# One comparison of a weight chunk on VectorE, split into a halving and a plain bf16 comparison

## The chip, the cores and the metric

The kernel runs on all 8 cores of one Trainium2 chip. Each core computes one of the 8 sequences of the batch; the weights are the same on every core, and each core prepares them for itself. The time is that of the slowest core in device microseconds. Engines are called PE (TensorE), DVE (VectorE), ACT (ScalarE), POOL (GpSimd) and SP (SyncE) as in the profile.

## The reference

A pre-norm transformer block on `x` of shape (8, 512, 256):

```
x = x + attention(layernorm(x))      # 32 heads of 8, softmax, a relative position bias
x = x + ffn(layernorm(x))            # gate_up 256 -> 2 x 1024, silu(gate) * up, rms_norm, proj 1024 -> 256
```

The two weights of the second half are quantised to three values in groups of 64 before they are used. That is the part the change touches:

```
w     = w_fp32.astype(bfloat16)
w_g   = w.reshape(-1, 64)
scale = clip(mean(abs(w_g), axis=-1), 1e-08)
q     = clip(round(w_g / scale), -1, 1)       # 0 where |w| <= scale / 2, else the sign of w
w_hat = (q * scale).reshape(w.shape)
return w + (w_hat - w)                        # in bf16
```

So whether a weight becomes 0 is one comparison of its magnitude with half the scale of its group.

## The kernel before, in words

The program of a core has three stages. First it normalises `x`, projects queries, keys and values and splits queries and keys into bf16 parts. Then comes the attention, in 16 units (`u`, two heads each). Last come the output projection, the second norm and the feed-forward layer.

In a unit, PE computes 8 tiles of scores (L894, 128 queries by 512 keys), each into one of three PSUM banks that are used in turn. DVE adds the position bias to each tile and takes the row maximum (L807, an operation with an accumulator read behind it, 8 of them a unit), and that frees the bank for the next score matmul (`bank_free`). POOL splits the 8 maxima of a unit into bf16 parts (L770 to L773), PE transposes them (L899), and they come back as rows of the query operand. With these PE computes the shifted scores transposed (L913, and the near bias L922), ACT takes the exponential (L847), and PE multiplies by the values (L943). PE's instructions stand in one order that is written out ahead of time (`TENSOR_ORDER`), so a score matmul that waits for a bank holds back everything behind it.

The quantisation of the feed-forward weights runs in pieces inside these units. The weights come in 12 chunks `b` of 128 x 512. Chunk `b` is taken up in unit `3 + b`, between the second and the third score tile (`SUM_AT = {(3 + b, 2): b}`). On the way of a chunk:

- ACT writes magnitudes and signs in bf16 (`magnitudes`), one unit earlier.
- PE sums the magnitudes over groups of 64 (`group_sums`, L311) into one of the three score banks.
- DVE makes the scale from that bank (`scales`, L318), then the comparison (`over_half`, L323), both before the unit's third tile.
- POOL does four operations on 128 x 512 elements: two in `difference` (L328, L329) and two in `signed` (L333, L334). In its order they stand behind the split of that unit's maxima, so they run at the beginning of the next unit, one behind the other, each waiting for the one before. Behind some of them stands the issue of a weight transfer (L416).

All twelve results must be there before the feed-forward layer starts (`hat_ready`).

Of the kernel before, what the change touches and what calls it, by code (L numbers as in the profile page):

```python
# [5 lines left out]
BF16 = mybir.dt.bfloat16  # L6
F16 = mybir.dt.float16
ALU = mybir.AluOpType
# [4 lines left out]
P = 128  # L13
# [27 lines left out]
WB = 512  # L41
# [4 lines left out]
MAG_BUFS = 3  # L46
# [135 lines left out]
def build(nc, x, wqk_t, wv_t, wo_t, rel_x, w_gu, w_p, fixed, out):  # L182
    with ExitStack() as ctx:
# [37 lines left out]
        d["parts_out"] = [sem(f"parts_out{a}") for a in range(4)]  # L221
        d["raw_in"] = [sem(f"raw_in{n}") for n in range(RAWS)]
        quantise = quantisation(nc, d, sb, sem)
        projections = project_qkv(nc, d, sb, sem, x, wqk_t, wv_t, wo_t, rel_x, w_gu, w_p, fixed)
        for name in ("sync_later", "load_raw", "load_wo", "low_parts", "project_half", "head", "rest_of", "late_rows"):
# [52 lines left out]
def quantisation(nc, d, sb, sem):  # L278


    ps, w_raw = d["ps"], d["w_raw"]
    w_abs = sb("w_abs", [P, MAG_BUFS, WB], BF16)
    w_sgn = sb("w_sgn", [P, MAG_BUFS, WB], BF16)
    w_scale = sb("w_scale", [P, 2, WB], BF16)
    w_over = sb("w_over", [P, 2, WB], BF16)
    w_dif = sb("w_dif", [P, WB], BF16)
    signs_ready = sem("signs_ready")
    sums_done = sem("sums_done")
    scale_ready = d["scale_ready"] = sem("scale_ready")
    over_ready = sem("over_ready")  # L290
    hat_ready = d["hat_ready"] = sem("hat_ready")

    def result(b):

        if b < GU_STEPS:
            block = WB * (b // RAW_STEPS)
            return d["w_guT"][:, b % RAW_STEPS, block:block + WB]
        first = (b - GU_STEPS) * WB // D
        return d["w_pT"][:, first:first + WB // D, :].rearrange("p j o -> p (j o)")

    def magnitudes(act, b):
        act.wait_ge(d["raw_in"][b // RAW_STEPS], 16)

        if b >= MAG_BUFS:
            act.wait_ge(hat_ready, b - MAG_BUFS + 1)
        nc.scalar.activation(w_abs[:, b % MAG_BUFS], w_raw[:, b], ACT.Abs).then_inc(signs_ready, 1)
        nc.scalar.activation(w_sgn[:, b % MAG_BUFS], w_raw[:, b], ACT.Sign).then_inc(signs_ready, 1)

    def group_sums(pe, b, bank):
        pe.wait_ge(signs_ready, 2 * b + 1)  # L310
        nc.tensor.matmul(ps[:, bank, :], d["grp_ones"][:], w_abs[:, b % MAG_BUFS], start=True, stop=True  # L311
                         ).then_inc(sums_done, 1)

    def scales(dve, b, bank):
        dve.wait_ge(sums_done, b + 1)
        if b >= 2:
            dve.wait_ge(hat_ready, b - 1)
        nc.vector.tensor_scalar(w_scale[:, b % 2], ps[:, bank, :], 1.0 / QG, 1e-8, ALU.mult, ALU.max  # L318
                                ).then_inc(scale_ready, 1)

    def over_half(dve, b):
        dve.wait_ge(scale_ready, b + 1)
        nc.vector.scalar_tensor_tensor(out=w_over[:, b % 2], in0=w_scale[:, b % 2], scalar=0.5 + 2.0 ** -9,  # L323
                                       in1=w_abs[:, b % MAG_BUFS], op0=ALU.mult, op1=ALU.is_lt).then_inc(over_ready, 1)

    def difference(chain, b):
        chain.eng.wait_ge(over_ready, b + 1)
        chain.link(nc.gpsimd.tensor_tensor(w_dif[:], w_scale[:, b % 2], w_abs[:, b % MAG_BUFS], ALU.subtract))  # L328
        chain.link(nc.gpsimd.tensor_tensor(w_dif[:], w_abs[:, b % MAG_BUFS], w_dif[:], ALU.add))  # L329

    def signed(chain, b):
        chain.eng.wait_ge(signs_ready, 2 * b + 2)
        chain.link(nc.gpsimd.tensor_tensor(w_dif[:], w_dif[:], w_over[:, b % 2], ALU.mult))  # L333
        nc.gpsimd.tensor_tensor(result(b), w_dif[:], w_sgn[:, b % MAG_BUFS], ALU.mult).then_inc(hat_ready, 1)  # L334

    return {"magnitudes": magnitudes, "group_sums": group_sums, "scales": scales, "over_half": over_half,
            "difference": difference, "signed": signed}

# [1025 lines left out]
```

## Time and profile before

| | |
|---|---|
| time, median of 3 runs | 212.52 us (212.05 to 223.49) |
| the profiled execution's time | 212.4 us |
| its span, on the slowest core (core 3) | 210.7 us |
| spans of the other cores | 202.9 to 207.4 us |
| PE busy | 188.2 us, 89% |
| DVE busy | 149.1 us, 71% |
| ACT busy | 109.5 us, 52% |
| POOL busy | 106.5 us, 51% |

The span runs from the first to the last instruction of a core; what lies around it in the profiled execution is 212.4 - 210.7 = 1.7 us. A busy share is an average over three stages with different limits; the attention, in which the changed operation lies, runs from about 21 to about 167 us of the span. A matmul's end is modelled in the records, so PE's share is not a measure of how near it is to its peak.

### The profile page before, as it was taken

What the parts mean: (1) busy time and instruction counts of PE and PEld (TensorE: products, weight loads), DVE (VectorE), ACT (ScalarE), POOL (GpSimd) and SP (SyncE); (2) the same over time, 40 slices, a digit from 0 to 9 for tenths busy, and PEclk for the clock granted to TensorE, in tenths of its full rate; (3) what the DMA queues carried; (4) which work ended last, traced back from release to release, by engine and by line L of the source; (5) the groups of instructions that cost most, each with busy time, mean ns of one, the idle gap of its engine ahead of it and who ended that gap; (6) DMA issues with size and microseconds to landing.
All of it is one profiled execution on the core that took longest, in us unless ns stands there. A gap on an engine that the chain in (4) does not pass through costs nothing.

```text
span 210.7 us, 3962 instructions; the slowest of 8 cores (202.9 to 210.7 us)
## 1 busy us (share of the span) xinstructions
PE 188.2 (89%) x1387; PEld 80.1 (38%) x1387; DVE 149.1 (71%) x392; ACT 109.5 (52%) x173; POOL 106.5 (51%) x175
## 2 busy tenths in 40 slices
PE   4989589998898997998998988999998887999993
PEld 2734234332232222222222322222222265888882
DVE  2759926999888889889579888667950889423321
ACT  3134112557668558747277668536877634453340
POOL 5613623353769869948826866681900012343441
PEclk9999958999999999998599999589999999999999
DMA  5664337058541561510401211001002000000101
GB/s 133 184 132 107 96 96 216 18 131 266 182 100 53 153 193 47 175 65 9 132 3 50 90 53 50 29 2 51 26 7 77 0 0 0 3 0 0 53 2 50
DMA packets 9309, 15.99 MB, mean 76 GB/s; under 512 B 1568, under 2 KB 5961, under 8 KB 9289
## 3 DMA queue, kind: packets, MB, share of 16 engines
q1 hardware_dynamic: 7913, 12.03, 18.7%
q0 software_dynamic: 944, 3.41, 6.0%
q10 hardware_dynamic: 432, 0.30, 0.5%
q8 instruction: 11, 0.18, 0.4%
q14 instruction: 9, 0.07, 0.1%
HBM read 10.85 MB, written 3.93 MB: 70 GB/s over the span
## 4 chain that ended last, share of the span: by engine, by line
PE 61%; DVE 27%; issue 4%; ACT 3%; POOL 2%; DMA 1%; POOLq 0%; DVEq 0%; ACTq 0%
DVE ps L807 13%; PE ps L943 12%; PE ps L894 11%; PE ps L913 8%; PE ps L1251 7%; PE ps L1264 6%; DVE w_over L323 5%; PE ps L922 5%; PE ps L679 3%; DVE w_scale L318 3%; PE ps L654 2%; DVE row_max L807 2%; ACT probs L847 1%; DMA rel_sb<-in_rel_x 1%; PE ps L934 1%
## 5 line engine op out<-in xcount | busy, mean ns | idle before, releaser
L807 DVE CUSTOM_DVE_ANT_0 ps<-ps,toep 128x512 f32<-128x512 f32 x128 | 85.8, 711 | 18.3 <-PE ps L894 17.6
L847 ACT ACTIVATE probs<-ps 128x1024 f32<-128x1024 f32 x64 | 65.3, 1023 | 44.2 <-PE ps L922 43.8
L894 PE MATMUL ps<-k_op,q_op 72*128 72x512 bf16 x120 | 48.4, 406 | 7.1 <-DVE row_max L807 7.0
L913 PE MATMUL ps<-q_op,k_op 123*128 123x512 bf16 x128 | 40.4, 398 | 0.4 <-ACT probs L847 0.4
L943 PE MATMUL ps<-probs,v_st 128*16 128x512 f32 x256 | 35.5, 622 | 0.6 <-ACT probs L847 0.6
L894 PEld LDWEIGHTS ps<-k_op,q_op 72*128 72x128 bf16 x120 | 11.7, 99 | 47.4 <-DVE row_max L807 28.0
L770 POOL CAST max_parts<-row_max 128x8 bf16<-128x8 f32 x16 | 3.5, 216 | 36.8 <-DVE row_max L807 36.8
L922 PE MATMUL ps<-near_t,hot 96*32 96x160 bf16 (+2 forms) x512 | 21.1, 238 | 0.0
L807 DVE DVE_READ_ACCUMULATOR2_ANT row_max<- 128x1 f32 x128 | 17.8, 139 | 0.0
L1123 DVE TENSOR_TENSOR probs<-probs,ps 128x256 f32<-128x256 f32 x16 | 6.7, 420 | 15.3 <-PE ps L1251 12.1
L922 PEld LDWEIGHTS ps<-near_t,hot 96*32 96x32 bf16 x512 | 7.9, 95 | 25.3 <-issue 25.3
L1251 PE MATMUL ps<-xnT,w_guT 128*128 128x256 f16 x128 | 16.4, 273 | 0.7 <-ACT xnT L1174 0.7
L913 PEld LDWEIGHTS ps<-q_op,k_op 123*128 123x128 bf16 x128 | 11.4, 101 | 14.1 <-issue 5.3
L1264 PE MATMUL ps<-w_pT,probs 128*128 128x256 f32 x64 | 16.7, 383 | 0.0
L329 POOL TENSOR_TENSOR w_dif<-w_abs,w_dif 128x512 bf16<-128x512 bf16 x12 | 15.5, 1290 | 0.9
L333 POOL TENSOR_TENSOR w_dif<-w_dif,w_over 128x512 bf16<-128x512 bf16 x12 | 15.1, 1262 | 0.9
L1069 POOL TENSOR_TENSOR probs<-probs 128x256 f32<-128x256 f32 x12 | 8.7, 726 | 13.1 <-ACT probs L1192 13.1
L1181 ACT ACTIVATE probs<-ps 128x256 f32<-128x256 f32 x16 | 6.1, 384 | 15.5 <-PE ps L1251 15.5
L1050 POOL TENSOR_TENSOR rstd<-var_eps,consts 128x1 f32<-128x1 f32 x4 | 2.4, 606 | 23.0 <-DVE var_eps L1102 23.0
L1251 PEld LDWEIGHTS ps<-xnT,w_guT 128*128 128x128 bf16 x128 | 12.4, 98 | 3.8 <-ACT xnT L1174 0.8
L328 POOL TENSOR_TENSOR w_dif<-w_scale,w_abs 128x512 bf16<-128x512 bf16 x12 | 13.8, 1153 | 0.0
L1081 DVE RECIPROCAL sums_T<-sums_T 96x128 f32<-96x128 f32 (+1 forms) x5 | 7.1, 1424 | 8.1 <-DMA sums_T<-ctx_scr 8.1
(125 smaller groups left out, 242.8 us busy)
## 6 DMA issues: line engine op xcount, KB each, us to landing
q_op<-parts_scr SPq DMA_DIRECT2D x8, 288.0 KB
k_op<-parts_scr SPq DMA_DIRECT2D x24, 96.0 KB
w_raw<-in_w_gu POOLq DMA_DIRECT2D x4, 512.0 KB, 6.1
ctx_scr<-ctx_sb SPq DMA_DIRECT2D x7, 256.0 KB, 2.0
parts_scr<-split SPq DMA_DIRECT2D x12, 128.0 KB, 3.7
w_raw<-in_w_p POOLq DMA_DIRECT2D x2, 512.0 KB, 6.4
wqk<-in_wqk_t SPq DMA_DIRECT2D x2, 384.0 KB, 6.9
x_sb<-in_x SPq DMA_DIRECT2D x2, 256.0 KB, 3.9
```

Of the source, the lines that this page charges most:

```text
L323: nc.vector.scalar_tensor_tensor(out=w_over[:, b % 2], in0=w_scale[:, b % 2], scalar=0.5 + 2.0 ** -9, in1=w_abs[:, b % MAG_BUFS], op0=ALU. ...
L328: chain.link(nc.gpsimd.tensor_tensor(w_dif[:], w_scale[:, b % 2], w_abs[:, b % MAG_BUFS], ALU.subtract))
L329: chain.link(nc.gpsimd.tensor_tensor(w_dif[:], w_abs[:, b % MAG_BUFS], w_dif[:], ALU.add))
L333: chain.link(nc.gpsimd.tensor_tensor(w_dif[:], w_dif[:], w_over[:, b % 2], ALU.mult))
L807: nc.vector.tensor_tensor_reduce(out=ps[:, bank, :], in0=ps[:, bank, :], in1=toep[:, P * qt:P * qt + S][:, ::-1], scale=1.0, scalar=-3.0e3 ...
L847: nc.scalar.activation(probs[:, T * pair + kt], ps[:, bank:bank + 2, :], ACT.Exp).then_inc(exp_done, 1)
L894: nc.tensor.matmul(ps[:, bank_of("tile", u, i), :], q_op[0:QK_ROWS, head, P * qt:P * qt + P], k_op[0:QK_ROWS, head, :], start=True, stop=T ...
L913: last = nc.tensor.matmul(ps[:, shift_bank(u, kt) + s, :], k_op[0:ALL_ROWS, head, P * kt:P * kt + P], q_op[0:ALL_ROWS, head, :], start=Tru ...
L922: last = nc.tensor.matmul(ps[32 * j:32 * j + 32, shift_bank(u, kt) + s, lo:hi], hot[:], near_t[:, off:off + hi - lo], start=False, stop=Tr ...
L943: last = nc.tensor.matmul(ps[32 * h:32 * h + VW, CTX_BANK, :], v_st[:, kt, GH * g + h, :], probs[:, T * (h // 2) + kt, h % 2, :], start=(k ...
L1251: last = nc.tensor.matmul(ps[:, banks[n % 2], 0:HALF_S], w_guT[:, i % C, first:first + P], x_T[:, i, cols], start=(i == 0), stop=(i == 2 * ...
L1264: last = nc.tensor.matmul(ps[:, DOWN[half][v], 0:D], hidden_T[n % 3][:, P * v:P * v + P], w_pT[:, j, :], start=(j == 0), stop=(j == NF - 1 ...
```

## The change

One instruction of DVE becomes two, with a semaphore between them, and there is one more 128 x 512 bf16 buffer. Before, `over_half` computed `scale * (0.5 + 2**-9) < |w|` in one `scalar_tensor_tensor`. Now a `tensor_scalar` writes `scale * 0.5` to `w_half`, and a `tensor_tensor` compares `w_half < |w|`. Inputs and outputs are bf16 in all three. The factor is 0.5 in place of 0.501953125. Nothing else is changed; PE, ACT, POOL and SP have the same instructions in the same order, and no instruction of DVE is moved past another.

```diff
@@ -283,10 +283,12 @@
     w_over = sb("w_over", [P, 2, WB], BF16)
+    w_half = sb("w_half", [P, WB], BF16)
     w_dif = sb("w_dif", [P, WB], BF16)
     signs_ready = sem("signs_ready")
     sums_done = sem("sums_done")
     scale_ready = d["scale_ready"] = sem("scale_ready")
+    half_ready = sem("half_ready")
     over_ready = sem("over_ready")
@@ -320,8 +322,10 @@
     def over_half(dve, b):
         dve.wait_ge(scale_ready, b + 1)
-        nc.vector.scalar_tensor_tensor(out=w_over[:, b % 2], in0=w_scale[:, b % 2], scalar=0.5 + 2.0 ** -9,
-                                       in1=w_abs[:, b % MAG_BUFS], op0=ALU.mult, op1=ALU.is_lt).then_inc(over_ready, 1)
+        nc.vector.tensor_scalar(w_half[:], w_scale[:, b % 2], 0.5, None, ALU.mult).then_inc(half_ready, 1)
+        dve.wait_ge(half_ready, b + 1)
+        nc.vector.tensor_tensor(w_over[:, b % 2], w_half[:], w_abs[:, b % MAG_BUFS], ALU.is_lt
+                                ).then_inc(over_ready, 1)
```

## Rows read from the trace of the kernel before

**Rows 1.** Spans and clocks: core, span, mean granted TensorE clock.

```profile
core 0: 206.5 us, clock 0.979
...
core 2: 202.9 us, clock 0.999
core 3: 210.7 us, clock 0.951
```

**Rows 2.** Chain of waits, core 3, pieces with L323: start us, us, what.

```profile
47.74 1.38 DVE w_over L323
...
129.86 0.74 DVE w_over L323
```

**Rows 3.** The same pieces of the chain on core 0.

```profile
46.51 1.39 DVE w_over L323
...
135.03 1.43 DVE w_over L323
```

**Rows 4.** Chain of waits on core 3, around one comparison.

```profile
71.39 0.56 DVE w_scale L318
71.94 0.02 issue
71.97 1.30 DVE w_over L323
73.27 0.61 DVE ps L807
73.88 0.06 DVE row_max L807
73.94 0.59 DVE ps L807
74.53 0.07 DVE row_max L807
74.60 0.05 issue
74.65 0.39 PE ps L894
```

**Rows 5.** Timeline of core 3, DVE: start us, us, engine, line, operation, output<-input.

```profile
71.25 0.69 DVE L318 TENSOR_SCALAR w_scale<-ps 128x512 bf16<-128x512 f32 x1
71.97 1.30 DVE L323 SCALAR_TENSOR_TENSOR w_over<-w_scale,w_abs 128x512 bf16<-128x512 bf16 x1
```

**Rows 6.** Timeline of core 3, POOL, the same stretch.

```profile
70.18 0.20 POOL L773 TENSOR_TENSOR max_parts<-max_rest,max_parts 128x8 bf16<-128x8 f32 x1
70.34 1.15 POOL L328 TENSOR_TENSOR w_dif<-w_scale,w_abs 128x512 bf16<-128x512 bf16 x1
71.57 1.16 POOL L329 TENSOR_TENSOR w_dif<-w_abs,w_dif 128x512 bf16<-128x512 bf16 x1
72.80 1.48 POOL L333 TENSOR_TENSOR w_dif<-w_dif,w_over 128x512 bf16<-128x512 bf16 x1
74.36 1.15 POOL L334 TENSOR_TENSOR w_guT<-w_dif,w_sgn 128x512 bf16<-128x512 bf16 x1
```

**Rows 7.** Timeline of core 3, DVE and then POOL, a comparison that began later.

```profile
63.85 0.81 DVE L323 SCALAR_TENSOR_TENSOR w_over<-w_scale,w_abs 128x512 bf16<-128x512 bf16 x1
...
62.97 1.15 POOL L328 TENSOR_TENSOR w_dif<-w_scale,w_abs 128x512 bf16<-128x512 bf16 x1
64.19 1.49 POOL L329 TENSOR_TENSOR w_dif<-w_abs,w_dif 128x512 bf16<-128x512 bf16 x1
```

**Rows 8.** Timeline of core 3, DVE and then POOL, the first chunk.

```profile
47.74 1.38 DVE L323 SCALAR_TENSOR_TENSOR w_over<-w_scale,w_abs 128x512 bf16<-128x512 bf16 x1
...
47.41 1.15 POOL L528 TENSOR_TENSOR split<-rest,split 128x512 bf16<-128x512 f32 x1
48.51 0.72 POOL L416 DMA_DIRECT2D w_raw<-in_w_gu  x1
```

**Rows 9.** All instructions of L323 on core 3: shortest, median, longest in ns.

```profile
L323 DVE SCALAR_TENSOR_TENSOR w_over<-w_scale,w_abs x12: 697/817/1503, 47.7 to 139.9; 128x512 bf16<-128x512 bf16 x12
```

**Rows 10.** Groups of DVE instructions by shape, core 3: busy us, mean ns, idle before.

```profile
L323 DVE SCALAR_TENSOR_TENSOR w_over<-w_scale,w_abs 128x512 bf16<-128x512 bf16 x12 | 12.2, 1021 | 0.4
L1114 DVE TENSOR_TENSOR x_hl<-ys,x_hl 128x256 f16<-128x256 f32 x4 | 1.7, 426 | 0.1
L606 DVE COPY k_op<-key_row 64x2048 bf16<-64x2048 bf16 x2 | 1.4, 692 | 0.0
L1113 DVE CAST x_hl<-ys 128x256 f16<-128x256 f32 x4 | 1.2, 294 | 0.1
L589 DVE TENSOR_SCALAR probs<-probs,fixed_sb 128x512 bf16<-128x512 f32 x2 | 1.0, 487 | 0.1
L590 DVE TENSOR_TENSOR first_q<-probs 128x512 bf16<-128x512 f32 x1 | 0.7, 693 | 0.0
L1082 DVE TENSOR_TENSOR cT<-cT,sums_T 128x512 f32<-128x512 f32 x1 | 0.7, 691 | 0.0
```

**Rows 11.** Waits on core 3: engine, line, waited for, us in total, times, longest.

```profile
POOL max_parts L770 <- DVE row_max L807: 36.8, 14, 6.6
PEld ps L894 <- DVE row_max L807: 28.0, 38, 1.7
DVE ps L807 <- PE ps L894: 17.6, 28, 1.8
```

## Prediction, made before the changed kernel was run

> **What bounds the kernel now.** I read the spans first. The slowest core, core 3, takes 210.7 us at a granted clock of 0.951; core 2 takes 202.9 us at 0.999 [rows 1]. The time to forecast is core 3's. Next the chain of waits: is the changed line on it? On core 3 ten of the 12 comparisons are whole pieces of it, the first and last in [rows 2]; on core 0 all 12 are [rows 3]. [Rows 4] shows why. DVE makes the scale, the comparison and two tiles without a gap, and only then the next score matmul has its bank. PE's order is fixed, so later DVE work here is a later everything. The waits agree: PE's weight loads for L894 waited 28.0 us for a row maximum, DVE waited 17.6 us for L894 [rows 11]. The two hold each other up, and a delay on either passes on.
>
> Then the line itself. One comparison takes 1021 ns in the mean [rows 10] but 697 at the least and 1503 at the most [rows 9], for the same shape. The timelines explain the spread. In [rows 5, 6] the comparison begins at 71.97 while POOL's L329 is running until 71.57 + 1.16 = 72.73, and it ends at 73.27, 0.54 us behind that end. In [rows 7] POOL's L328 ends at 64.12 and the comparison at 64.66: 0.54 again. In [rows 8] L528 ends at 48.56, the comparison at 49.12, 0.56 behind. So the comparison doesn't stream while a POOL operation on two tensors runs; it starts when that ends. The next POOL operation pays in turn: L333 takes 1.48 us in place of 1.15, L329 1.49 [rows 6, 7]. This is an exclusive turn, not sharing. POOL works through its four operations at the start of each unit, which is where DVE's comparison of the next chunk lies.
>
> **The change, part by part.** It takes away one instruction and adds two per chunk, 12 times, and a semaphore. I need three things: how long each lasts alone, when each gets its turn against POOL, and what of that is on the chain.
>
> *Alone.* A 256-element tensor_tensor takes 426 ns, a 512-element one 691 [rows 10]: 265 ns for 256 steps, 1.04 ns a step and about 0.16 us fixed. The old comparison at its least, 697, is one element a step. The cast of 256 f32 elements at 294 ns is 128 steps by that measure, and the copy of 2048 bf16 elements at 692 is 512 steps: two and four elements a step.
>
> The halving (one bf16 input, one bf16 output, like the copy) I take at four a step: 128 steps, 0.29 us. Bounds: 0.29 (the cast) and 0.49 (L589, tensor_scalar from f32, with a scalar read from a tensor) [rows 10]; if it had no fast form, 0.69. The bf16 tensor_tensor isn't in the trace. Bounds: 0.43 (two a step, as many steps as L1114) and 0.69 (L1082, L590) [rows 10]. I take 0.43, since its two 16-bit inputs leave it as close to the 16-bit copy as to the f32 rows; the other end goes into the range. The semaphore between costs what it costs between L318 and L323: 71.25 + 0.69 to 71.97, 0.03 us [rows 5]. So alone it is 0.29 + 0.03 + 0.43 = 0.75 against 0.70, near nothing.
>
> *Against POOL.* Let X be the POOL operation that is running when the halving begins (L329 in [rows 6]) and count from its end. Now: comparison done at +0.54, which is 512 steps. After: the halving gets its turn at X's end, as the comparison did, and is done at +0.14 (128 steps). The tensor_tensor begins at +0.17. But X's successor Y (L333) begins at 72.80, which is +0.07 [rows 6], ahead of the tensor_tensor. Nothing holds the turn for DVE between its two instructions. Y alone lasts 1.16 and ends at +1.23. Then the tensor_tensor streams its 256 steps and ends at +1.23 + 0.27 = +1.50. Against +0.54 that is **0.96 us later per chunk**. It holds whichever operation X is, as long as a Y stands behind it.
>
> The close point is who asks first. A POOL tensor_tensor of 8 elements takes 0.20 us [rows 6], so Y asks for its turn 0.20 or less behind its start, between +0.07 and +0.27. The tensor_tensor has 0.16 us fixed before and behind its stream, so it asks between +0.17 and +0.33. Y is likelier first. The Trainium skill's page SBUF — State Buffer, section "SBUF: two separate sides", has the shared port pair as an exclusive lock, held for the whole instruction by whichever starts first; it counts a DVE operation in a two-port mode or with two SBUF inputs. The 0.54 in three rows agrees with it, and by it Y is first. Against the change speaks also its page VectorE: DVE Perf Modes, section "Rules for kernel authors", by which one should minimise the number of chained DVE operations; by the duration alone that would be the 0.05 us above.
>
> *The first chunk.* Its Y is the issue of a transfer (L416), begun before X's end and done at 49.23, +0.67 [rows 8]. If that doesn't hold DVE up, the new pair ends at 0.17 + 0.43 = +0.60, 0.04 to 0.06 later than now; if it does, at +0.67 + 0.27 = +0.94, 0.4 later. I take 0.2.
>
> *POOL.* Y no longer waits 0.33 for a comparison; the operation behind it waits up to 0.27 less its own start. POOL is as fast or slightly faster, and it stood waiting 36.8 us for row maxima [rows 11], so I cost this at nothing; the cover would have to shrink by tens of us to matter.
>
> *The sum on core 3.* Nine later chunks on the chain by 0.96 is 8.6, with the first 8.8. If the two that are off the chain come onto it, 11 x 0.96 + 0.2 = 10.8. The slack of those two isn't known beyond nothing to 0.96 each, so I take the middle, 9.8. **212.4 + 9.8 = 222.2 us**; the median of the runs, 212.52, is as good as the profiled execution's own. Ends of this case: low, seven of the nine passed on, 7 x 0.96 + 0.2 = 6.9, 219.3; high, all eleven and a tensor_tensor at one element a step, 10.8 + 11 x 0.27 = 13.8, 226.2, and 0.8 on top for the clock, which sets cores apart by up to 7.8 us now [rows 1]: 227.
>
> **The rivals.**
>
> *The tensor_tensor is first* (it asks at once, or POOL is slow to ask). Then each chunk costs 0.17 + 0.43 - 0.54 = 0.06 us: 12 x 0.06 = 0.7, **213.1 us**. It decides if Y asks later than about +0.2. For it: the windows above overlap. Against: L333 ended at 74.28, 1.01 behind the comparison's end, and 504 elements of POOL cost 1.155 - 0.20 = 0.955, so POOL was streaming at most 0.05 us after DVE let go; it waits at the door. [...] Chance 0.26.
>
> *Faster: the halving is done under X.* If the halving needs no turn, it is over 0.29 behind its start, and the tensor_tensor stands waiting at X's end with half the steps: done at +0.27 in place of +0.54, 0.27 saved. That needs X to run 0.45 us or more past the start, as in [rows 5, 6] (0.76), and not in [rows 7] (0.27). With all 12 it is 3.2 us, **209.2 us**. Against: the halving is just the kind of instruction that runs four a step like the copy, and gets that only with more than one port's reads. Chance 0.06.
>
> *The change doesn't do what it says:* neither instruction has a fast form. The halving ends at +0.54, Y at +1.55 (as now), the tensor_tensor at +2.09: 1.55 x 11 = 17, **229.5 us**. The copy's 692 ns [rows 10] speaks against. Chance 0.04.
>
> *Absorbed:* DVE's later comparison uses up its own 17.6 us of waiting for L894 [rows 11], and 1 to 5 us are left, about **215.5 us**. [Rows 2, 3] speak against, since the pieces are whole. Chance 0.06. My forecast has 0.58.
>
> **How the numbers follow.** Within 2% (208.3 to 216.7, about what a measurement here can tell from no change): the second case 0.25, half of the absorbed, 0.03, and half of the faster one, 0.03: 0.31. Slower: 0.58 + 0.04 + 0.03 and 0.01 of the second, if its tensor_tensor runs at one element a step: 0.66. Faster by over 2% needs 0.35 saved in every chunk, more than any term gives; the other half of the faster case, 0.03, is for that. The forecast's own range is 219.3 to 227 and holds some 0.5; the range that reaches to the second case is 212.7 to 227, and leaves out the faster case, the 229.5 and tails, about 0.19.
>
> **What would show it.** In the profile after: w_half near 0.14 us behind X's end in its stretch; POOL's Y no longer 1.48 but about 1.16; the tensor_tensor 1.2 to 1.4 us long and ending 0.27 behind Y's end; PE's wait for row maxima up by some 9 us from 28.0. If instead the tensor_tensors last 0.43 and Y is 1.3 or more, the second case holds. If they end 0.54 behind Y, bf16 comparison runs at one element a step. If the pieces lengthen and the span doesn't, the chain reading was wrong.

## The result, and the profile after

| | before | after |
|---|---|---|
| time, median | 212.62 us (4 runs) | 229.78 us (4 runs, 229.10 to 230.64) |
| ratio, 95% interval | | 1.095 (1.081 to 1.109): slower |
| profiled execution, time and slowest span | 212.4, 210.7 us (core 3) | 230.64, 228.9 us (core 2) |
| DVE busy, POOL busy on that core | 149.1, 106.5 us | 158.5, 103.3 us |

The kernel became 17.2 us slower. The forecast was slower at 222.2 us, in a range up to 227, so it fell short by 7.6 us and its range missed. The direction was right, the size wasn't. In some executions of any kernel the cores of one die have a lower clock and the time is longer (one of the four before, at 223.49 us, and five of the six of the kernel with the 0.94 us pause below, which has no ratio for that reason), and the ratios leave them out.

Spans and clocks of the changed kernel, to be read beside [rows 1]. No core is faster than 221.4 us, and none has a clock above 0.95:

```profile
core 0: 224.2 us, clock 0.934
core 1: 227.7 us, clock 0.909
core 2: 228.9 us, clock 0.900
core 3: 223.3 us, clock 0.929
...
core 7: 221.4 us, clock 0.949
```

The timeline of core 2 after, one chunk, DVE first and POOL behind it. It answers to [rows 5, 6]:

```profile
85.08 0.42 DVE L325 TENSOR_SCALAR w_half<-w_scale 128x512 bf16<-128x512 bf16 x1
85.53 1.33 DVE L327 TENSOR_TENSOR w_over<-w_half,w_abs 128x512 bf16<-128x512 bf16 x1
86.78 0.69 DVE L811 CUSTOM_DVE_ANT_0 ps<-ps,toep 128x512 f32<-128x512 f32 x1
...
84.19 1.15 POOL L332 TENSOR_TENSOR w_dif<-w_scale,w_abs 128x512 bf16<-128x512 bf16 x1
85.42 1.15 POOL L333 TENSOR_TENSOR w_dif<-w_abs,w_dif 128x512 bf16<-128x512 bf16 x1
86.66 1.21 POOL L337 TENSOR_TENSOR w_dif<-w_dif,w_over 128x512 bf16<-128x512 bf16 x1
```

Read it from the end of L332, 84.19 + 1.15 = 85.34. The halving ends at 85.50, 0.16 behind. L333 begins at 85.42, before the halving has even ended, and runs its 1.15 us untouched to 86.57. The tensor_tensor, begun at 85.53, ends at 86.86, 0.29 behind L333's end: 1.52 behind L332's. The forecast's places were +0.14, +0.07, +1.23 and +1.50.

All instructions of the two lines on core 2, shortest, median and longest in ns, and the instructions of L333 (POOL's second operation, L329 before):

```profile
L325 DVE TENSOR_SCALAR w_half<-w_scale x12: 293/380/978, 47.7 to 156.1; 128x512 bf16<-128x512 bf16 x12
L327 DVE TENSOR_TENSOR w_over<-w_half,w_abs x12: 426/1328/1334, 48.7 to 156.5; 128x512 bf16<-128x512 bf16 x12
L333 POOL TENSOR_TENSOR w_dif<-w_abs,w_dif x12: 1147/1152/1157, 55.6 to 165.5; 128x512 bf16<-128x512 bf16 x12
```

The shortest values are the two instructions alone: 293 ns, four elements a step, and 426 ns, two a step, just as taken. The tensor_tensor was short once in 12, in the first chunk; the other eleven took 1.29 to 1.33, and each ended 1.51 or 1.52 behind the end of the POOL operation that was running when its halving began. POOL's L333 is never stretched any more. All eleven are pieces of the chain of waits of this core, the first and the last of them being:

```profile
56.96 1.33 DVE w_over L327
...
156.46 1.33 DVE w_over L327
```

The waits of the slowest core after, beside [rows 11]. PE's loads waited 32.0 us for a row maximum in place of 28.0, and PE's matmuls of that line 14.2 in place of 7.0 (the page before, line L894); ACT waited 60.9 us for PE in place of 43.8:

```profile
ACT probs L851 <- PE ps L926: 60.9, 54, 3.0
...
PEld ps L898 <- DVE row_max L811: 32.0, 36, 2.3
...
DVE ps L811 <- PE ps L898: 24.8, 35, 2.0
...
PE ps L898 <- DVE row_max L811: 14.2, 12, 2.2
```

And then this, which the forecast hadn't. Busy time and granted clock (the third number from the end) of core 2 after, in two stretches that follow each other around that same chunk:

```profile
84.00:87.60 3.60, 1.37 (x18) 0.48 (x15) 3.53 (x8) 3.11 (x5) 3.41 (x4) 1.00 0.01 2
87.60:94.00 6.40, 6.40 (x34) 1.52 (x35) 3.53 (x10) 2.05 (x2) 3.46 (x8) 0.51 0.48 148
```

In the first stretch PE is busy for 1.37 of 3.60 us, since it waits for DVE, and the clock is at 2.4 GHz. In the second the granted clock is 0.51, which is the lower of the two levels, 1.2 GHz, and PE is busy all the time: now it is PE that is late. The pages' 40 slices of the span say the same for the whole attention, where a 9 is a mean clock of 0.9 or more and a lower digit a slice with more time at the lower level. Core 3 before, and core 2 after:

```profile
PEclk9999958999999999998599999589999999999999
PEclk9999769999985996799599769958999988999998
```

How much is that? In a profiled execution there are eight cores with the same program and different mean clocks. A straight line through the eight spans over the eight clocks gives 162 us per unit of clock before, and 202.5 us at clock 1; after, 153 us per unit and 213.6 us at clock 1. So the difference with the clock always at its upper level is an estimated **11.1 us**, and the rest goes with the clock: on the slowest core (1 - 0.951) x 162 = 7.9 us before and (1 - 0.900) x 153 = 15.3 us after, **7.4 us** more. Together 18.5, against 18.2 between the two slowest spans. The second line is drawn far beyond its points, which end at 0.949; the scatter of both leaves some 1.4 us of doubt in the 11.1 and in the 7.4.

### The profile page after: what moved, and what is told of

Same layout as the page of the kernel before. It is cut to its first block, busy times and chain, and to the rows that moved or that the text cites. A ratio compares the mean times of both kernels' runs of the same rounds, so it can differ in the third digit from the quotient of the medians.

```text
span 228.9 us, 3974 instructions; the slowest of 8 cores (221.4 to 228.9 us)
## 1 busy us (share of the span) xinstructions
PE 199.2 (87%) x1387; PEld 82.5 (36%) x1387; DVE 158.5 (69%) x404; ACT 109.5 (48%) x173; POOL 103.3 (45%) x175
## 4 chain that ended last, share of the span: by engine, by line
PE 60%; DVE 28%; issue 4%; ACT 3%; POOL 2%; DMA 1%; POOLq 0%; DVEq 0%; ACTq 0%
DVE ps L811 12%; PE ps L898 11%; PE ps L947 11%; PE ps L917 8%; DVE w_over L327 7%; PE ps L1255 6%; PE ps L1268 5%; PE ps L926 5%; DVE w_scale L320 3%; PE ps L683 3%; DVE w_half L325 3%; PE ps L1233 2%; PE ps L658 2%; DVE row_max L811 2%; ACT probs L851 1%
## 5 line engine op out<-in xcount | busy, mean ns | idle before, releaser
L851 ACT ACTIVATE probs<-ps 128x1024 f32<-128x1024 f32 x64 | 65.2, 1022 | 61.2 <-PE ps L926 60.9
L898 PE MATMUL ps<-k_op,q_op 72*128 72x512 bf16 x120 | 51.8, 434 | 14.4 <-DVE row_max L811 14.2
L917 PE MATMUL ps<-q_op,k_op 123*128 123x512 bf16 x128 | 43.5, 425 | 0.4 <-ACT probs L851 0.4
L947 PE MATMUL ps<-probs,v_st 128*16 128x512 f32 x256 | 38.2, 666 | 0.6 <-ACT probs L851 0.6
L898 PEld LDWEIGHTS ps<-k_op,q_op 72*128 72x128 bf16 x120 | 12.2, 103 | 59.1 <-DVE row_max L811 32.0
L774 POOL CAST max_parts<-row_max 128x8 bf16<-128x8 f32 x16 | 3.4, 214 | 56.9 <-DVE row_max L811 56.9
L926 PE MATMUL ps<-near_t,hot 96*32 96x160 bf16 (+2 forms) x512 | 21.9, 247 | 0.0
L917 PEld LDWEIGHTS ps<-q_op,k_op 123*128 123x128 bf16 x128 | 11.9, 105 | 15.3 <-issue 7.6
L1127 DVE TENSOR_TENSOR probs<-probs,ps 128x256 f32<-128x256 f32 x16 | 6.7, 420 | 15.3 <-PE ps L1255 13.7
L327 DVE TENSOR_TENSOR w_over<-w_half,w_abs 128x512 bf16<-128x512 bf16 x12 | 15.0, 1251 | 0.4
L337 POOL TENSOR_TENSOR w_dif<-w_dif,w_over 128x512 bf16<-128x512 bf16 x12 | 14.1, 1178 | 0.9
L333 POOL TENSOR_TENSOR w_dif<-w_abs,w_dif 128x512 bf16<-128x512 bf16 x12 | 13.8, 1152 | 0.9
L332 POOL TENSOR_TENSOR w_dif<-w_scale,w_abs 128x512 bf16<-128x512 bf16 x12 | 13.8, 1154 | 0.0
```

What stands on the lines that cost most here:

```text
L327: nc.vector.tensor_tensor(w_over[:, b % 2], w_half[:], w_abs[:, b % MAG_BUFS], ALU.is_lt).then_inc(over_ready, 1)
L851: nc.scalar.activation(probs[:, T * pair + kt], ps[:, bank:bank + 2, :], ACT.Exp).then_inc(exp_done, 1)
L898: nc.tensor.matmul(ps[:, bank_of("tile", u, i), :], q_op[0:QK_ROWS, head, P * qt:P * qt + P], k_op[0:QK_ROWS, head, :], start=True, stop=T ...
L917: last = nc.tensor.matmul(ps[:, shift_bank(u, kt) + s, :], k_op[0:ALL_ROWS, head, P * kt:P * kt + P], q_op[0:ALL_ROWS, head, :], start=Tru ...
L926: last = nc.tensor.matmul(ps[32 * j:32 * j + 32, shift_bank(u, kt) + s, lo:hi], hot[:], near_t[:, off:off + hi - lo], start=False, stop=Tr ...
L947: last = nc.tensor.matmul(ps[32 * h:32 * h + VW, CTX_BANK, :], v_st[:, kt, GH * g + h, :], probs[:, T * (h // 2) + kt, h % 2, :], start=(k ...
```

## The experiments

Theory A: DVE loses its turn at the port it shares with POOL between its two instructions, which is some 11 us on the chain; TensorE, left idle longer, falls to its lower clock more often, which is the other 7. The rivals are that the pair or the new comparison is dear by itself, and that the rest of the loss comes from the port and not from the clock.

### One instruction in place of two

```diff
-        nc.vector.tensor_scalar(w_half[:], w_scale[:, b % 2], 0.5, None, ALU.mult).then_inc(half_ready, 1)
-        dve.wait_ge(half_ready, b + 1)
-        nc.vector.tensor_tensor(w_over[:, b % 2], w_half[:], w_abs[:, b % MAG_BUFS], ALU.is_lt
+        nc.vector.tensor_tensor(w_over[:, b % 2], w_scale[:, b % 2], w_abs[:, b % MAG_BUFS], ALU.is_lt
```

> The changed kernel without its halving: one bf16 tensor_tensor per chunk compares the whole scale with the magnitude, so the halving is left out. Theory A (DVE loses its turn at the port between its two instructions): with one instruction it waits for one POOL operation only, as before, and ends 0.27 us behind that operation's end in place of 0.54; 12 x 0.27 = 3.2 us less than before, 209 us, and a clock no lower than before. Theory B (the bf16 tensor_tensor with two inputs is itself held up more than the old instruction): it stays about 1.3 us long and the time near 222 us or more.

This kernel leaves the halving out, so it compares with the whole scale and its output isn't the reference's. It took 205.04 us, ratio 0.957 (0.947 to 0.967): faster than before, and 25 us faster than the changed kernel. The kernel before, run beside it, took 214.92 us in the median, some 2 us more than beside the other kernels; this ratio and those of the half pause and of the eight matmuls below are taken against it. The timeline of core 2:

```profile
70.51 1.04 DVE L325 TENSOR_TENSOR w_over<-w_scale,w_abs 128x512 bf16<-128x512 bf16 x1
...
70.11 1.16 POOL L331 TENSOR_TENSOR w_dif<-w_abs,w_dif 128x512 bf16<-128x512 bf16 x1
71.35 1.21 POOL L335 TENSOR_TENSOR w_dif<-w_dif,w_over 128x512 bf16<-128x512 bf16 x1
```

L331 ends at 71.27, the tensor_tensor at 71.55, 0.28 behind, half of the old 0.54. So the new comparison is a better instruction than the old one. What costs is that something stands ahead of it. The time fell by more than the expected 3.2 us: the line through the cores ends at 200.2 us at clock 1, 2.3 under the kernel before, and the rest goes with the clocks, which rose (0.977 to 1.0).

### The same delay without the port

```diff
+        nc.vector.tensor_reduce(out=pause[:], in_=d["toep"][:, 0:770], op=ALU.max, axis=AX.X)
```

This stands behind the old comparison in the kernel before; in the second kernel the columns are 310.

> The kernel before with a pause on DVE behind each comparison: a tensor_reduce over 770 f32 columns of a constant tile, one element a step and one input, so about 0.16 + 0.80 = 0.96 us without a turn at the shared port, the same delay as the change's. Theory A (the delay on the chain gives some 10 us, and TensorE, which stands idle longer, gets the half clock more often, which gives the other 8): about 229 us, clocks of 0.90 to 0.95 as in the changed kernel, POOL's operations as before. Theory B (the other 8 us come from the port, for instance from POOL or transfers held up by the halving): about 223 us and clocks as before, 0.95 to 1.0.

> The same pause at half the size: 310 columns, about 0.48 us behind each comparison. If each us of delay on the chain costs one us and the clock's share grows with it, 12 x 0.48 = 5.8 us and 2 to 5 us of clock: 219 to 223 us, mean clocks between those of before and of the changed kernel. If the clock falls only from some length of idle time on, 218 us with clocks as before.

The pause took 942 ns. The six executions took 227.61 to 236.62 us, with a median of 230.78. In the shortest the clocks were 0.921 to 0.951, and the line through its cores ends at 214.4 us at clock 1; in the profiled one, 229.99 us, they were 0.914 to 0.951 and the line ends at 212.4. Each end is good to about 2 us, so the delay is worth some 10 to 12 us, beside 12 x 0.94 = 11.3 of pauses. POOL's operations are stretched by the old comparison (up to 1.49 us) as before and not by the pause. That is theory A's result on both halves: a plain wait on DVE, without the port, makes the time and the clock fall off as in the changed kernel. It doesn't carry the last us.

The half pause took 462 ns, and the kernel 217.50 us, ratio 1.015 (1.004 to 1.025). The lines of the three executions behind the ratio end at 205.8, 207.7 and 208.3 us at clock 1, 3 to 6 us above before, beside 12 x 0.46 = 5.5 of pauses. Their slowest cores had clocks of 0.942 to 0.954, near the 0.951 of the slowest core before, though the mean of all cores was 0.958 in place of 0.977. So the expectation's first range, 219 to 223 with 2 to 5 us of clock, missed, and its other case, 218 with the clocks as before, lies nearer: at this size the slowest core lost little more than the delay. At twice the size the kernel loses some 14 us. The loss grows faster than the delay, and by these runs in the clock; that it does so on the chain too isn't shown.

### TensorE kept busy in the wait

Eight matmuls of zeros, just ahead of the score matmul that waits for the late comparison; four of them in the kernel before.

```diff
+        def keep_busy(u):
+            for _ in range(8):
+                nc.tensor.matmul(ps[BASE:P, bank_of("max", u, 0), P:S], d["idle"][:, BASE:P], d["idle"][:, P:S],
+                                 start=True, stop=True)
...
+            if kind == "tile" and 3 <= n < 3 + STEPS and i == MAX_AT[n - 1]:
+                keep_busy(n - 1)
```

> The changed kernel with 8 idle matmuls (128 x 64 weights, 384 columns, 0.16 us each at full clock, 1.3 us together) on TensorE just ahead of the score matmul that waits for the late comparison, in each of the 12 units. Theory A (the second half of the loss is TensorE's half clock after idle time): the fill lies in idle time, the clock is kept near 1.0, and the time is 202.9 + 10.6 + 1.8 of before's undisturbed core, about 215 to 218 us. Theory B (the clock is a by-product that costs nothing): the same 229 us, or more by what of the fill isn't covered.

> The kernel before with 4 of the idle matmuls (0.16 us each, 0.64 us together) ahead of the same score matmul in each of the 12 units. If the slowest core of before is slow by the half clock after idle time, its mean clock goes from 0.951 to near 1.0 and the time to that of its least disturbed core, 202.9 + 1.8, so 205 to 207 us. If TensorE's own time on the chain counts more, 4 x 0.16 x 12 = 7.7 us more: 220 us.

With the fill the changed kernel takes 220.08 us in place of 229.78, 9.7 us less, although TensorE has 96 matmuls more to do. Against the kernel before, the ratio is 1.027 (1.014 to 1.041), which doesn't clear 2%. The same chunk's stretch on core 2 of this kernel:

```profile
84.00:91.00 7.00, 6.46 (x60) 2.00 (x65) 6.30 (x18) 3.81 (x6) 5.56 (x9) 1.00 0.42 140
```

The clock stays at its upper level, and so it does in the slices of this kernel's slowest core, core 4:

```profile
PEclk9999959999999999999999999999999969999999
```

Over all cores it is 0.974 to 0.992. The cores' line ends at 214.5 us at clock 1, beside 213.6 without the fill, which is no difference that these lines can tell. So the loss splits as theory A has it: the delay is untouched and most of the clock's part is gone. The time missed the expected 215 to 218 by 2 us; the slowest core still had 0.974.

In the kernel before, four matmuls gave 209.51 us, ratio 0.986 (0.984 to 0.989), where 205 to 207 was expected. Six of the eight cores came to 0.983 or more, but the slowest still had 0.973. So of the 8 us that the clock takes from the kernel before this fill gets some 3 back, a change that is clear of the scatter but under 2%.

### The chunk taken up where POOL is nearly done

```diff
-SUM_AT = {(3 + b, 2): b for b in range(STEPS)}
+SUM_AT = {(3 + b, 6): b for b in range(STEPS)}
```

> The changed kernel with each chunk taken up ahead of the unit's seventh score tile in place of its third. POOL is then in the last of its four operations or past it. Theory A (the pair loses because a POOL operation comes in between): halving 0.3 to 0.5 us and tensor_tensor 0.43 us with nothing between, so within 1% of the old instruction at the same place (e3_before_at6), and near or below the time of before. Theory B (the pair is dear by itself, as two instructions with a semaphore): it stays 8% above e3_before_at6.

> The kernel before with each chunk taken up ahead of the seventh tile. The old comparison then waits little for POOL, 0.70 to 0.85 us in place of 1.02 to 1.12 in the mean. Theory A: 12 x 0.3 = 3 us less, 208 to 211 us, if the other place costs TensorE's order nothing. Rival: the place between the second and third tile was good for TensorE, and the time is 212 us or more in spite of the shorter comparison.

The pair at this place: 204.77 us, ratio 0.964 (0.962 to 0.967). The old comparison: 200.81 us, ratio 0.946 (0.944 to 0.948), the fastest kernel of the study and far under the 208 to 211 expected. The comparison was shorter as expected (0.74 us in the mean in place of 1.02, 3.4 us over 12 chunks), but at clock 1 the gain is 6.1 us (196.4), and the slowest core's clock rose from 0.951 to 0.977. What of this is POOL and what is a better place in PE's order wasn't separated. The pair loses 4.0 us here in place of 17.2, which isn't within the 1% expected. The timeline of core 2 of the first shows why; here both cases stand in one kernel. DVE, two chunks, and POOL at the same times:

```profile
64.91 0.33 DVE L325 TENSOR_SCALAR w_half<-w_scale 128x512 bf16<-128x512 bf16 x1
65.27 1.33 DVE L327 TENSOR_TENSOR w_over<-w_half,w_abs 128x512 bf16<-128x512 bf16 x1
...
104.08 0.43 DVE L325 TENSOR_SCALAR w_half<-w_scale 128x512 bf16<-128x512 bf16 x1
104.54 0.43 DVE L327 TENSOR_TENSOR w_over<-w_half,w_abs 128x512 bf16<-128x512 bf16 x1
...
63.93 1.15 POOL L337 TENSOR_TENSOR w_dif<-w_dif,w_over 128x512 bf16<-128x512 bf16 x1
65.16 1.15 POOL L338 TENSOR_TENSOR w_guT<-w_dif,w_sgn 128x512 bf16<-128x512 bf16 x1
...
103.20 1.16 POOL L338 TENSOR_TENSOR w_guT<-w_dif,w_sgn 128x512 bf16<-128x512 bf16 x1
```

At 65.27 a last POOL operation stands behind the one that the halving waited for, and the tensor_tensor takes 1.33. At 104.54 none stands behind, and it takes 0.43. Same instructions, same operands, 0.90 us apart. Five of this core's twelve chunks are of the first kind, at most 5 x 0.96 = 4.8 us, beside 4.0 between the two kernels. It is no exact account: four of the five stand in the chain, with pieces of 0.51 to 1.15 us. The old comparison at the later place, where on the slowest core it waits for POOL by more than 0.06 us in one chunk only:

```profile
L323 DVE SCALAR_TENSOR_TENSOR w_over<-w_scale,w_abs x12: 691/692/1167, 51.1 to 132.8; 128x512 bf16<-128x512 bf16 x12
```

Its median is 692 ns, beside 817 in [rows 9].

### The halving from PSUM, the comparison from PSUM

```diff
 # e8, from the changed kernel: ahead of the scale; the halving from SBUF is gone
+        nc.vector.tensor_scalar(w_half[:], ps[:, bank, :], 0.5 / QG, 0.5e-8, ALU.mult, ALU.max
+                                ).then_inc(half_ready, 1)
 # e9, from the kernel before: ahead of the scale; the comparison behind it is gone
+        nc.vector.scalar_tensor_tensor(out=w_over[:, b % 2], in0=ps[:, bank, :], scalar=(0.5 + 2.0 ** -9) / QG,
+                                       in1=w_abs[:, b % MAG_BUFS], op0=ALU.mult, op1=ALU.is_lt)
```

> The changed kernel with the halving made from the PSUM bank (0.69 us, one element a step, no turn at the shared port), ahead of the scale, so that the pair needs one turn only. Theory A: the tensor_tensor waits for one POOL operation and ends 0.27 us behind it; it starts 0.7 us later than the old one, so the whole costs 0 to 0.7 us more than before per chunk: 210 to 220 us, well below the changed kernel's 229.8, although DVE has 0.4 us more of work per chunk than the changed kernel. Theory B (work on DVE counts, not turns): 12 x 0.4 more than the changed kernel, 234 us.

> The kernel before with the comparison read from the PSUM bank in place of the scale in SBUF, ahead of the scale (the sum isn't rounded to bf16 before it is compared). One of its inputs is then in PSUM. Theory A (only an instruction with two inputs in SBUF waits for POOL's turn): 0.70 us in every chunk, also where a POOL operation runs, and POOL's operations 1.15 us in all places; 12 x 0.35 = 4 us less than before, 208 us, less what the bank held 0.6 us longer costs. Rival (any two-input instruction waits): 0.8 to 1.5 us as before.

The halving from PSUM gave 227.01 us, ratio 1.067 (1.059 to 1.074). That is outside the 210 to 220 expected. Its tensor_tensor behaved: 436 to 1195 ns on the slowest core, and where it waited it ended 0.27 to 0.29 behind the one POOL operation that was running. But with 0.60 us for the extra instruction and 0.90 in the mean for the tensor_tensor, DVE is 0.4 to 0.5 us later per chunk than before, the score bank is held 0.6 us longer, and clocks fell to 0.92 to 0.951. How its 14.8 us divide between these wasn't separated (the cores' line is of little help, with 237 us per unit of clock and 203.6 at clock 1, give or take 3), and so it tells little between the theories.

The comparison from PSUM is clear. It gave 204.96 us, ratio 0.965 (0.963 to 0.968), more than the 4 us expected. All twelve comparisons of the slowest core; the POOL operation that ran beside ten of them; and the one that was stretched to 1.48 in [rows 6]:

```profile
L318 DVE SCALAR_TENSOR_TENSOR w_over<-ps,w_abs x12: 685/686/689, 47.1 to 132.0; 128x512 bf16<-128x512 f32 x12
...
L328 POOL TENSOR_TENSOR w_dif<-w_scale,w_abs x12: 1151/1153/1163, 53.7 to 139.9; 128x512 bf16<-128x512 bf16 x12
...
L333 POOL TENSOR_TENSOR w_dif<-w_dif,w_over x12: 1151/1154/1158, 56.2 to 142.4; 128x512 bf16<-128x512 bf16 x12
```

A POOL tensor operation ran beside every one of them, and neither side lost more than some 10 ns. With one of its two inputs in PSUM the instruction needs no turn. The time fell by 7.4 us, of which the shorter comparisons explain some 4; the rest wasn't traced.

### No halving on DVE

ScalarE writes twice the magnitude, and DVE compares the scale with it.

```diff
+        nc.scalar.activation(w_twice[:, b % MAG_BUFS], w_raw[:, b], ACT.Abs, scale=2.0).then_inc(twice_ready, 1)
...
+        dve.wait_ge(twice_ready, b + 1)
+        nc.vector.tensor_tensor(w_over[:, b % 2], w_scale[:, b % 2], w_twice[:, b % MAG_BUFS], ALU.is_lt
```

> No halving on DVE at all: ScalarE writes twice the magnitude into a buffer of its own (one more activation of 0.62 us per chunk), and one bf16 tensor_tensor compares the scale with it. Theory A: the time of the tensor_tensor alone, 205 us, since ScalarE stood waiting more than 40 us in the attention; both the kernel before and the changed one are beaten. Rival: the added activation delays the exponentials on the chain by 0.62 us in each unit, 12 x 0.62 = 7 us: 212 us.

> e10_twice (twice the magnitude from ScalarE, one bf16 tensor_tensor) with the chunk taken up ahead of the seventh tile, as in e3_before_at6. Theory A: 0.43 us where POOL is past its operations and 0.45 to 0.9 where it isn't, against 0.74 in the mean of e3: 12 x 0.2 to 0.27 less, 197.5 to 199 us, the fastest of all. Rival: ScalarE's added activation now counts, since DVE has given up the place on the chain: 200.8 us or more.

204.78 us, ratio 0.965 (0.960 to 0.970), as expected: the plain bf16 comparison is worth having, if the factor comes from an engine that has time. At the later place the same gave 207.98 us (0.981, 0.975 to 0.986), slower than the old instruction there. Its rival holds: no comparison stands in the chain of the slowest core, where three did in the kernel with the old one at this place, and ScalarE's activations stand in it in six chunks. The chain of waits on core 2 around one chunk:

```profile
92.04 0.62 ACT w_abs L308
92.67 0.25 ACT w_sgn L309
92.92 0.17 issue
93.08 0.62 ACT w_twice L310
93.70 0.15 ACT max_rows L835
93.85 0.45 issue
94.30 1.06 PE ps L917 x2
```

DVE's comparison has left the chain and ScalarE's three activations stand on it, 0.62 of them new, ahead of the copy of the maxima (L835) for which PE waits. PE's own idle time ahead of L917 for that copy is 4.3 us. At clock 1 the lines give 197.3 us here and 196.4 for the old comparison at this place, and the slowest cores' clocks are 0.953 and 0.977, so most of the 7 us between the two kernels goes with the clock.

## Why the prediction was wrong, point by point

- **What bounds the kernel.** Right. In the kernel after, the tensor_tensor is a piece of the chain in all 11 later chunks, on every core. The sign of it was there too: PE waited 11 us longer for row maxima (4.0 in its loads, 7.2 in its matmuls), where some 9 were forecast.
- **What each instruction takes alone.** Right: 293 and 426 ns against 0.29 and 0.43.
- **The turn that is lost between the two.** Right in the mechanism and its places, to 0.02 us, and in all 11 chunks. The old one ended at +0.54, the new pair at +1.51 or +1.52. The one-instruction kernel and the two cases in one kernel (1.33 and 0.43) show the cause. That POOL would be first was given as likelier, and it was first every time. The Trainium skill's page SBUF — State Buffer, section "SBUF: two separate sides", holds here with the exclusive lock; its rule that a two-input DVE operation counts only with both inputs in SBUF is borne out by 685 to 689 ns with one input in PSUM.
- **POOL at nothing.** Right: it stood waiting 56.9 us for row maxima on core 2, in place of 36.8.
- **The first chunk.** The lower bound was true: the transfer's issue doesn't hold DVE up (0.43 us beside it), and the pair ended at +0.62, 0.06 later than before. 0.2 was some 0.15 too much.
- **How many chunks count.** The middle between nine and eleven was one too few. At clock 1 the loss is 11.1 us, give or take 1.4; 11 x 0.97 + 0.06 = 10.7.
- **The clock. This is the step that failed.** It was put as 0.8 us on top of the upper end of the range and as nothing in the sum, and it measures 7.4 us on the slowest core by the lines, while the fill gave back 9.7 us of the time. The 7.8 us of [rows 1] stood beside the 0.8, but nothing led from the one to the other. The sign that it mattered was in [rows 1]: core 3 at 0.951 was 7.8 us behind core 2 at 0.999, so 0.01 of clock cost 1.6 us. The forecast read that as a spread between cores and not as a price of PE's waiting. A change that makes PE wait 0.96 us longer in 11 places had to be charged for it. The Trainium skill's page TensorE: Matmul & The Clock Gate, section "HAM oscillation — how this bites in real kernels", tells of a kernel whose waits let the clock fall again and again between bursts; the two stretches above, PE busy for 1.37 of 3.60 us and then a clock of 0.51, agree.
- **The rivals.** The case without fast forms gave 229.5 us and lies by the measured time, with a mechanism that is refuted: both instructions have their fast forms. A number that fits isn't a cause that fits. The case in which the tensor_tensor comes first never occurred in the 11 chunks, and nothing was absorbed.

## What to carry to other kernels

Two dependent DVE instructions with both inputs in SBUF, or in a fast form, are not one longer one while POOL runs a chain of its own: POOL's next operation comes in between, so count from its end, not from the sum of the durations. Keep such work where POOL is idle, or keep it one instruction with an input from PSUM (as two, with the halving from PSUM, it stayed 6.7% slower); moving the old comparison from the third to the seventh tile alone gave 5.4%, part of it perhaps by its place in PE's order. And where TensorE waits for a delayed engine, price the clock as well as the delay. A line through the spans of the cores over their clocks gives a first price: here 7 us on top of a delay of 11. It is rough, as its slope was 72 to 237 us per unit in kernels that differ little, so let a run decide, such as a pause of the same length or a fill of the wait.

## What the hardware showed that wasn't expected

- An 0.94 us pause on DVE in 12 places took TensorE's mean clock from 0.95 to 1.0 down to 0.91 to 0.95; 96 idle matmuls brought the changed kernel's clock from 0.90 to 0.95 up to 0.974 to 0.992 and its time down by 9.7 us.
- The issue of a transfer on POOL (0.72 us) and a bf16 tensor_tensor on DVE (0.43 us) ran at the same time without either being longer.
- A bf16 tensor_tensor of 512 elements takes 426 ns, the time of 256 f32 elements, while the scalar_tensor_tensor on the same operands takes 691 at its best (in the kernel with the later place).
